# A low-rank FFN at the end of an eight-core fusion block: the first and last tile pairs computed in two column parts, and the text rows of the last product turned

### What does this kernel compute?

```python
def _L0_ffn_ref(x, U1, V1, b1, U2, V2, b2):
    B, S = (4, 1024)
    P = jnp.einsum('bsd,dr->bsr', x, U1)                      # 256 -> 64
    H = jax.nn.gelu(jnp.einsum('bsr,rf->bsf', P, V1) + b1)    # 64 -> 1024
    Q = jnp.einsum('bsf,fr->bsr', H, U2)                      # 1024 -> 64
    return jnp.einsum('bsr,rd->bsd', Q, V2) + b2              # 64 -> 256

h = h + _L0_attn_ref(_layernorm(h, axis=-1), Wq, bq, Wk, bk, Wv, bv, Wo, bo, orf)
h = h + _L0_ffn_ref(_layernorm(h, axis=-1), U1, V1, b1, U2, V2, b2)
```

### What does the change do?

The up products of the first two hidden tiles are made in two parts, columns 0 to 127 and 128 to 263, and the first part waits for the first part of `pr` alone. The GELUs of the first pair and of the last pair of tiles are each taken in two parts (12 GELUs in place of 8), and all down products are made in two parts, into two PSUM banks, so that each part has its own end and its own copy to `uT`. The last product of the 8 text rows is turned: `v2` is the stationary operand and the 8 token columns move, in two blocks of 128 outputs, so its result, its residual and its store have 128 partitions of 16 numbers instead of 8 rows of 256. GpSimd adds `b2` to these in that layout, from two new columns of the packed weights, and the host turns the rows back. The padding of `uT` is gone with its memset.

```diff
--- before.py
+++ after.py
@@ -59,7 +59,7 @@
 ORF_COLS = [("orf_pair", 128), ("norm_pair", 128)]
 QRY_COLS = [("WqT", 512), ("bq", 256)]
 OUT_COLS = [("WoT", 512), ("bo", 256)]
-REST_COLS = [("head_mask", 128), ("den_mask", 256), ("U1", 256), ("b1f", 8), ("b2f", 256), ("V1", 1024), ("U2", 512), ("V2", 256)]
+REST_COLS = [("head_mask", 128), ("den_mask", 256), ("U1", 256), ("b1f", 8), ("b2f", 256), ("b2_col", 2), ("V1", 1024), ("U2", 512), ("V2", 256)]
 
 TXT_V, TXT_Q, TXT_K = 0, 2 * TXT, 3 * TXT
 N2T = 2 * P + 2 * TXT
@@ -135,7 +135,7 @@
         wo, bor = halves(part(outw, OUT_COLS, "WoT")), part(outw, OUT_COLS, "bo")
         u1 = halves(part(restw, REST_COLS, "U1"))
         u2 = halves(part(restw, REST_COLS, "U2"), FT)
-        v1, v2, b1f, b2r, mask, den_mask = (part(restw, REST_COLS, n) for n in ("V1", "V2", "b1f", "b2f", "head_mask", "den_mask"))
+        v1, v2, b1f, b2r, b2_col, mask, den_mask = (part(restw, REST_COLS, n) for n in ("V1", "V2", "b1f", "b2f", "b2_col", "head_mask", "den_mask"))
 
 
         bkv = sb("bkv", [P, 2 * D])
@@ -201,14 +201,16 @@
         mv2 = sb("mv2", [P, TILES2, 2])
         ve2 = sb("ve2", [P, TILES2])
         p_raw = sb("p_raw", [P, N2])
-        yb = sb("yb", [P, TILES2, D])
+        yb = sb("yb", [P, TILES2 - 1, D])
         rs2 = sb("rs2", [P, TILES2])
         y2 = sb("y2", [P, TILES2, D])
         y2T = sb("y2T", [P, KD, N2])
         pr = sb("pr", [P, N2])
         act_ff = sb("act_ff", [P, FT, N2])
-        uT = sb("uT", [P, TILES2 * P])
-        res = sb("res", [P, TILES2, D])
+        uT = sb("uT", [P, N2])
+        res = sb("res", [P, TILES2 - 1, D])
+        yb_txt = sb("yb_txt", [P, KD, OWN_TXT])
+        res_txt = sb("res_txt", [P, KD, OWN_TXT])
 
 
         ps = ctx.enter_context(nc.psum_tensor("ps", [P, 8, 512], F32))
@@ -224,10 +226,15 @@
 
         KVT_BANK, DEN_BANK, NUM_BANK = [4, 5], 6, [4, 5]
         R_BANK, X2_BANK, P_BANK, ROOT_BANK = [1, 2, 0], [3, 6, 7], 4, 5
-        F_BANK, U_BANK, Y2_BANK = [1, 2, 0, 3, 6, 7, 4], 5, [2, 0, 3]
+        UPS = [(0, "first"), (1, "first"), (0, "last"), (1, "last"), (2, "all"), (3, "all"), (4, "all"), (5, "all"), (6, "all"), (7, "all")]
+        GELUS = [(0, "first"), (1, "first"), (0, "last"), (1, "last"), (2, "all"), (3, "all"), (4, "all"), (5, "all"),
+                 (6, "first"), (7, "first"), (6, "last"), (7, "last")]
+        F_BANK = {(0, "first"): 2, (1, "first"): 3, (0, "last"): 6, (1, "last"): 4, 2: 0, 3: 1, 4: 2, 5: 3, 6: 6, 7: 4}
+        U_BANK, Y2_BANK = {"first": 5, "last": 7}, [2, 0, 3]
         U1_BANK = 2
 
         FIRST_COLS, LAST_COLS = slice(0, P), slice(P, N2)
+        FF_COLS = {"first": FIRST_COLS, "last": LAST_COLS, "all": slice(0, N2)}
         p_first, p_last = ps[:, P_BANK, FIRST_COLS], ps[:, R_BANK[2], LAST_COLS]
         root_first, root_last = ps[:, ROOT_BANK, FIRST_COLS], ps[:, R_BANK[0], LAST_COLS]
 
@@ -301,6 +308,9 @@
         def slot(g):
             return RING if g == TXT_TILE else g % RING
 
+        def up_bank(i, part):
+            return F_BANK[i if part == "all" else (i, part)]
+
         def xT_chunk(c):
             return xT[:, KD * CHUNK * c:KD * CHUNK * (c + 1)]
 
@@ -346,9 +356,11 @@
             sp.dma_start(restw[:], rest_w).then_inc(rest_in, 16)
 
 
-            for t in range(TILES2):
+            for t in range(TILES2 - 1):
                 sp.wait_ge(fin_ready[t], 1)
-                sp.dma_start(out[t * P:t * P + ROWS2[t], :], res[0:ROWS2[t], t, :]).then_inc(out_stored, 16)
+                sp.dma_start(out[t * P:(t + 1) * P, :], res[:, t, :]).then_inc(out_stored, 16)
+            sp.wait_ge(fin_ready[TILES2 - 1], 1)
+            sp.dma_start(out[OWN_IMG:N2, :].rearrange("t (a n) -> (t a) n", n=KD * OWN_TXT), res_txt[:].rearrange("p k t -> p (k t)")).then_inc(out_stored, 16)
             sp.wait_ge(out_stored, 16 * TILES2)
 
         @block.gpsimd
@@ -361,7 +373,6 @@
             nc.gpsimd.memset(kphi[:, :, :, :, P:P + 1], KERNEL_EPS)
             nc.gpsimd.memset(qphi[:, :, N2:N2P], 1.0).then_inc(pads_set, 1)
             nc.gpsimd.memset(att[:, :, N2:TILES2 * P], 0.0)
-            nc.gpsimd.memset(uT[:, N2:TILES2 * P], 0.0)
             nc.gpsimd.memset(hb[:, TILES2 - 1, :], 0.0).then_inc(pool_set, 2)
 
             def rstd(e):
@@ -443,9 +454,12 @@
                 cols = group_cols(tiles)
                 pool.wait_ge(var2_ready, i + 1)
                 nc.gpsimd.tensor_tensor(rs2[:, cols], ve2[:, cols], mhalf[:, cols], ALU.pow).then_inc(rstd2_ready, 1)
-            for t in range(TILES2):
+            for t in range(TILES2 - 1):
                 pool.wait_ge(y_copied[t], 1)
                 nc.gpsimd.tensor_tensor(yb[:, t, :], y2[:, t, :], b2r, ALU.add).then_inc(yb_ready, 1)
+            pool.wait_ge(y2T_ready, TILES2)
+            by_token = b2_col.rearrange("p (k t) -> p k t", t=1).to_broadcast([P, KD, OWN_TXT])
+            nc.gpsimd.tensor_tensor(yb_txt[:], y2T[:, :, OWN_IMG:N2], by_token, ALU.add).then_inc(yb_ready, 1)
 
         @block.scalar
         def _(act):
@@ -587,10 +601,15 @@
             copy_p(FIRST_COLS, p_first, 1)
             copy_p(LAST_COLS, p_last, 2)
             act.wait_ge(rest_in, 16)
-            for i in range(FT):
-                act.wait_ge(ff_done, i + 1)
-                nc.scalar.activation(act_ff[:, i, :], ps[:, F_BANK[i % len(F_BANK)], 0:N2], ACT.Gelu_apprx_tanh,
+            def gelu(i, part):
+                up_of = (i, part) if (i, part) in UPS else (i, "all")
+                act.wait_ge(ff_done, UPS.index(up_of) + 1)
+                cols = FF_COLS[part]
+                nc.scalar.activation(act_ff[:, i, cols], ps[:, up_bank(*up_of), cols], ACT.Gelu_apprx_tanh,
                                      bias=b1f[:, FORDER[i]:FORDER[i] + 1]).then_inc(gelu_ready, 1)
+
+            for i, part_of in GELUS:
+                gelu(i, part_of)
 
         @block.vector
         def _(dve):
@@ -840,16 +859,18 @@
             scale_p(FIRST_COLS, root_first, 1)
             scale_p(LAST_COLS, root_last, 2)
 
-            dve.wait_ge(u_done, 1)
-            dve.wait_ge(pool_set, 2)
-            nc.vector.tensor_copy(uT[:, 0:P], ps[:, U_BANK, 0:P]).then_inc(u_ready, 1)
-            nc.vector.tensor_copy(uT[:, P:N2], ps[:, U_BANK, P:N2]).then_inc(u_ready, 1)
-
-            for t in range(TILES2):
-                r = ROWS2[t]
+            for i, part_of in enumerate(("first", "last")):
+                cols = FF_COLS[part_of]
+                dve.wait_ge(u_done, i + 1)
+                nc.vector.tensor_copy(uT[:, cols], ps[:, U_BANK[part_of], cols]).then_inc(u_ready, 1)
+
+            for t in range(TILES2 - 1):
                 dve.wait_ge(yb_ready, t + 1)
                 dve.wait_ge(y_done, t + 1)
-                nc.vector.tensor_tensor(res[0:r, t, :], ps[0:r, Y2_BANK[t], 0:D], yb[0:r, t, :], ALU.add).then_inc(fin_ready[t], 1)
+                nc.vector.tensor_tensor(res[:, t, :], ps[:, Y2_BANK[t], 0:D], yb[:, t, :], ALU.add).then_inc(fin_ready[t], 1)
+            dve.wait_ge(yb_ready, TILES2)
+            dve.wait_ge(y_done, TILES2)
+            nc.vector.tensor_tensor(res_txt[:], halves(ps[:, Y2_BANK[TILES2 - 1], 0:KD * OWN_TXT]), yb_txt[:], ALU.add).then_inc(fin_ready[TILES2 - 1], 1)
 
         @block.tensor
         def _(pe):
@@ -1222,28 +1243,48 @@
             spread_root(1)
             spread_root(2).then_inc(root_done, 1)
 
-            def up(i):
-                f, rows = FORDER[i], slice(RANK * (i % 2), RANK * (i % 2 + 1))
-                nc.tensor.matmul(ps[:, F_BANK[i % len(F_BANK)], 0:N2], v1[rows, f * P:(f + 1) * P], pr[rows, :], start=True, stop=True).then_inc(ff_done, 1)
-
-            def down(i):
-                side = i % 2
-                ins = nc.tensor.matmul(ps[RANK * side:RANK * (side + 1), U_BANK, 0:N2], u2[:, FORDER[i], :], act_ff[:, i, :],
-                                       start=i < 2, stop=i >= FT - 2, tile_position=(0, RANK * side))
-                if i == FT - 1:
-                    ins.then_inc(u_done, 1)
-
+            def up(i, part):
+                f, rows, cols = FORDER[i], slice(RANK * (i % 2), RANK * (i % 2 + 1)), FF_COLS[part]
+                nc.tensor.matmul(ps[:, up_bank(i, part), cols], v1[rows, f * P:(f + 1) * P], pr[rows, cols], start=True, stop=True).then_inc(ff_done, 1)
+
+            def down(i, part):
+                side, cols = i % 2, FF_COLS[part]
+                pe.wait_ge(gelu_ready, GELUS.index((i, part) if (i, part) in GELUS else (i, "all")) + 1)
+                return nc.tensor.matmul(ps[RANK * side:RANK * (side + 1), U_BANK[part], cols], u2[:, FORDER[i], :], act_ff[:, i, cols],
+                                        start=i < 2, stop=i >= FT - 2, tile_position=(0, RANK * side))
+
+            pe.wait_ge(pr_ready, 1)
+            up(0, "first")
+            up(1, "first")
             pe.wait_ge(pr_ready, 2)
-            for i in range(FT):
-                if i >= len(F_BANK):
-                    pe.wait_ge(gelu_ready, i - len(F_BANK) + 1)
```

(37 more changed lines are left out.)

### What did one profiled run look like?

The page is one execution under the profiler, slowest core; times in us unless marked ns, Lnnn a source line. Parts: engine busy times, 40 slices in busy tenths (PEclk is TensorE's granted clock), DMA queues, the critical chain, the costliest instruction groups (busy, mean ns, idle before and its releaser), DMA issues.

```text
span 72.0 us, 1842 instructions; the slowest of 8 cores (70.3 to 72.0 us)
## 1 busy us (share of the span) xinstructions
PE 64.9 (90%) x746; PEld 45.6 (63%) x746; DVE 38.1 (53%) x116; ACT 30.2 (42%) x57; POOL 30.3 (42%) x44
## 2 busy tenths in 40 slices
PE   4998499999999999998999999999989899799740
PEld 4992446667578887774879767774554588675410
DVE  2030654997599779872993234520178868300260
ACT  0433072204754836068317175445524506279000
POOL 7100140300820051099999999999800004940000
PEclk9999999999999999999999999999999999999999
DMA  0986998999963000000000000000000000000022
GB/s 9 302 153 69 335 256 169 369 425 407 276 182 55 0 0 0 9 0 0 0 9 0 0 0 9 0 5 0 9 0 0 0 0 0 9 0 0 0 78 72
DMA packets 2810, 5.77 MB, mean 80 GB/s; under 512 B 457, under 2 KB 1233, under 8 KB 2674
## 3 DMA queue, kind: packets, MB, share of 16 engines
q1 hardware_dynamic: 2464, 5.45, 25.3%
q0 software_dynamic: 48, 0.13, 1.3%
q10 hardware_dynamic: 290, 0.07, 0.4%
HBM read 5.38 MB, written 0.27 MB: 79 GB/s over the span
## 4 chain that ended last, share of the span: by engine, by line
PE 76%; DMA 9%; DVE 4%; ACT 3%; issue 3%; SPq 1%; DVEq 0%
PE ps L925 11%; PE ps L918 10%; DMA xT<-in_xcol 9%; PE ps L1012 7%; PE ps L878 5%; PE ps L1017 5%; PE ps L1051 5%; PE ps L1185 4%; PE ps L1231 4%; ACT kphi L503 3%; PE ps L1227 3%; PE ps L1155 2%; PE ps L968 2%; PE ps L1038 2%; DVE res L852 2%
## 5 line engine op out<-in xcount | busy, mean ns | idle before, releaser
L503 ACT ACTIVATE kphi<-ps 128x1024 f32<-128x1024 f32 x8 | 8.2, 1030 | 11.3 <-PE ps L1017 11.3
L371 POOL TENSOR_TENSOR rs<-vw,mhalf 128x2 f32<-128x2 f32 (+1 forms) x5 | 3.8, 751 | 16.4 <-DVE vw L663 16.4
L401 POOL TENSOR_TENSOR ksum<-ksum,kphi 128x1024 f32<-128x1024 f32 x4 | 9.0, 2253 | 0.6
L918 PE MATMUL ps<-wkv,xT 128*128 128x512 f32 x16 | 7.6, 598 | 0.0
L678 DVE SCALAR_TENSOR_TENSOR kvt<-ps,sc,bkv 128x512 f32<-128x512 f32 x8 | 5.8, 746 | 2.3 <-PE ps L925 2.2
L925 PE MATMUL ps<-wkv_parts,x_parts 128*128 128x512 f32 x24 | 6.7, 413 | 0.0
L1012 PE MATMUL ps<-orf,ks 32*128 32x128 f32 x128 | 5.8, 296 | 0.1
L1012 PEld LDWEIGHTS ps<-orf,ks 32*128 32x128 f32 x128 | 4.3, 185 | 2.3 <-issue 1.5
L878 PE MATMUL ps<-xT,tokw 128*128 128x256 f32 x16 | 4.3, 390 | 1.2 <-DMA xT<-in_xcol 1.2
L1017 PE MATMUL ps<-orfw,ksq 32*128 32x128 f32 x128 | 5.1, 273 | 0.0
L859 PE MATMUL ps<-ones 128*128 128x128 f32 x18 | 4.2, 430 | 1.0 <-POOL ones L356 1.0
(11 more groups left out here) (145 smaller groups left out, 123.5 us busy)
## 6 DMA issues: line engine op xcount, KB each, us to landing
restw<-in_rest_w SPq DMA_DIRECT2D x1, 1348.0 KB, 10.9
xT<-in_xcol SPq DMA_DIRECT2D x4, 256.0 KB, 7.9
xh<-in_xrow SPq DMA_DIRECT2D x4, 256.0 KB, 8.2
kvw<-in_kv_w SPq DMA_DIRECT2D x1, 512.0 KB, 3.6
qryw<-in_qry_w SPq DMA_DIRECT2D x1, 384.0 KB, 9.1
outw<-in_out_w SPq DMA_DIRECT2D x1, 384.0 KB, 7.9
out<-res SPq DMA_DIRECT2D x2, 128.0 KB
tokw<-in_tok_w SPq DMA_DIRECT2D x1, 129.5 KB, 3.5
```

The costliest lines, as they stand in the source:

```text
L371: nc.gpsimd.tensor_tensor(rs[:, cols], vw[:, 1, cols], mhalf[:, cols], ALU.pow).then_inc(rstd_ready, 1)
L401: nc.gpsimd.tensor_tensor(ksum[0:r], a, kphi[0:r, slot(g), :, :, 0:P], ALU.add).then_inc(ksum_ready, 2 if before == 1 else 1)
L503: nc.scalar.activation(by_pair, ps[0:r, S_BANK:S_BANK + PPH, 0:KD * P].rearrange("p j (k m) -> p j k m", k=KD), ACT.Exp).then_inc(phi_read ...
L918: ins = nc.tensor.matmul(ps[:, rotation_bank(e), 0:2 * D], halves(xT_chunk(c))[:, k, tile_cols(g)], wkv[:, k, :], start=k == 0, stop=k == ...
```

### How long did it take before?

| | us |
|---|---|
| time of the kernel before, median of 3 | 75.41 |
| its runs | 75.41, 75.41, 74.15 |
| the profiled execution: its own time | 74.03 |
| the profiled execution: span of the slowest core (core 7) | 72.0 |
| spans of the eight cores | 70.3 to 72.0 |
| mean granted TensorE clock of each core | 0.997 to 1.000 |

### What was predicted before the run?

Bound: the last ten microseconds, a serial chain paced mid-way by ScalarE's GELUs. Earlier start (0.7 us) and split cost (0.8) cancel; about 0.65 us remains behind; in sum 0.6 less, 74.03 to 73.4-73.5. Predicted 73.5 us, 72.9 to 74.7.

### Did it help?

New time over old: 0.9907, so faster.

| | before | after |
|---|---|---|
| median of 20 runs each, us | 74.41 | 73.76 |
| ratio after / before | | 0.9907, 95% interval 0.9880 to 0.9935 |
| profiled execution, spans of the cores | 70.3 to 72.0 | 70.4 to 72.4 |
| core 7: from the start of `pr` to the end of the span | 72.0 - 61.79 = 10.21 | 71.6 - 62.46 = 9.14 |
| the same, mean of the eight cores | 9.91 | 9.22 |

A forecast was written before the change was run, and what follows sets the result against it.

The forecast's parts named there:

- The first GELU starts 0.7 us earlier: Front of the FFN chain: first up pair needs only pr's first part, so the first GELU starts near 62.65, not 63.36.
- Eight half GELUs for four whole ones cost ScalarE 0.8 us: ScalarE's GELU block: a half takes about 0.29 us, a split one 0.58 instead of 0.385, 0.8 us more over four.
- Behind the GELUs: Last downs 0.2 us less, first part of uT copied meanwhile: first last-product at about 66.9 instead of 67.54.
- The tail: Turned text rows take 0.41 us off VectorE; SyncE issues stores 0.46 us apart, so nearly nothing more reaches the end.
- The way to the other side: Half GELUs at 0.36 us, half downs behind, text store late: 0.6 us lost on ScalarE, 0.3 at store; 74.4 us.
- The other two parts of the fear: TensorE's 16 half downs fall behind as well; the text store's small pieces land late, 0.3 us lost at the store.

### Why was the prediction right, and where one of its steps was not?

**The outcome.** Forecast were 73.5 us and a gain of 0.6 us against the profiled execution's 74.03. Measured were 73.76 against 74.41 us, 0.65 us less by the medians and 0.69 us by the ratio (0.9907, 0.9880 to 0.9935). The base of 74.03 was one execution, 0.38 us below the later median; that the forecast time still came within 0.3 us of the measured one says less than the gain does. The main cause: the serial chain of the FFN (up products, GELUs, down products, copies to `uT`, last products, residuals, stores) became shorter at both ends, by about a third of a microsecond each, after the price of the split. All times here and below are counted from when VectorE begins the first part of `pr`, mean of the eight cores. At the front the first up products and with them the first GELUs no longer wait for the second part of `pr`; with this part alone (and the text rows turned) the chain ended 0.29 us earlier than in the kernel before (9.62 against 9.91 us). At the back the first 128 columns are gathered while the last GELUs still run; with this part alone (and the text rows turned) the end came 0.33 us earlier (9.58). Together 9.22, 0.69 us earlier. At the first residual, which no store disturbs, the three gains (front alone, back alone, both) are 0.33, 0.36 and 0.69 us. The times of the two partial kernels (ratios 0.9930 and 0.9911, intervals about half a per cent to each side) lie on the same side but do not separate them; the sizes rest on the traces, where eight cores agree within 0.03 us as far as the residuals.

**The first GELU starts 0.7 us earlier.** Right in kind, 0.64 us in size: it started 0.93 us after `pr` began, not 1.57. Of this 0.42 us come from the first up product, which starts at 0.34 instead of 0.76, and 0.22 us from the half products, after whose start the first GELU follows in 0.59 instead of 0.81 us.

**Eight half GELUs for four whole ones cost ScalarE 0.8 us.** This term was sized too large. The estimate came from copies of 256 and 128 columns (0.38 and 0.28 us). The block of GELUs grew from 3.08 to 3.70 us, by 0.62. With one pair of tiles split instead of two it took 3.39, so each split pair of tiles costs 0.31 us. That is nearly the whole profit of the early start: last GELU at 4.62 after `pr` began, 4.65 before. The prediction had the earlier start and the longer block cancel, and they do. This is also why each end of the change alone is worth only a third of a microsecond: the front gains 0.64 and pays 0.31.

**Behind the GELUs.** Forecast was a first last-product at 66.9 instead of 67.54 on core 7, 0.64 us earlier; measured 0.69. Before, the first copy to `uT` came 0.75 us behind the last GELU, since it waited for the last down products of all 264 columns. Now it starts level with the end of the last GELU, because the GELUs that it needs ended two half GELUs earlier. A little of this is lost again: the first last-product starts 0.43 us after the copy does, 0.35 us before, because the half downs of the second part still stand ahead of it on TensorE.

**The tail.** Here the result was as forecast and the reason was not. It was said that the turned text rows would bring nearly nothing, because SyncE issues the three stores one behind the other, 0.46 us apart (their starts lie 0.43 us apart in the mean). They brought nothing at the end: turned alone, the last residual ended 0.33 us earlier and the chain at 9.94 instead of 9.91 us; with the splits kept and the rows turned back, it ended at 9.20 instead of 9.22. The step that failed is this reason: it took the issues, one behind the other, for what holds the end. With the text store taken off that queue and issued from ScalarE's, 0.32 us earlier, the mean end came 0.12 us earlier instead of 0.3, and this much is the spread of three cores: on the other five the ends lie at 9.09 to 9.14 us in the changed kernel and at 9.07 to 9.14 with the store moved. With the store moved the end was also the same with the rows turned or not (9.10 and 9.09). The earlier issued text store landed at the same moment, 8.76 against 8.78 us on one core.

What the runs show in its place: wherever the trace has the text store's landing (five kernels), the span ends 0.38 us after it; and issued from ScalarE's queue that store's first piece moves at about 8.0 us, whether the issue starts at 6.86 (rows turned, 7.98) or at 7.18 (rows turned back, 8.02), while the 256 KB of the image rows move from 7.1 to 8.2 us. So the end goes with the image rows' stores: with all three stores on SyncE's queue it came 2.89 to 2.95 us after the first store's issue began, in six kernels, and 2.8 us in the two with the text store moved. What makes the text store wait, the data on the DMA engines or the preparation of the stores ahead of it, stays open: no run made the image rows' stores smaller.

The Trainium skill, in "DMA: Bandwidth & Descriptors", section "Specifications", puts the smallest transfer that runs at line rate at 512 B and says that smaller ones are read, modified and written. The turned text store has pieces of 64 B; with the text rows turned back (8 pieces of 1 KB) the chain ended at 9.20 us, with them turned at 9.22, so at 8 KB in all the trace shows no price for it.

The Trainium skill, in "DMA: Bandwidth & Descriptors", section "Anatomy of one DMA — SWDGE (gpsimd) path", has about 2 us fixed for a DMA and says that most of it is the receipt of the last write. These stores are issued by another path, and here it is otherwise: of 2.47 us on one core from the first issue (68.77) to the last landing (69.64 + 1.6 = 71.24), 0.8 pass before bytes move, 1.3 while they move, and about 0.4 after.

**The way to the other side.** The fear was half GELUs at nearly the pace of whole ones (0.36 us). Whole ones took 3.08 / 8 = 0.385 us; with eight halves and four whole in 3.70, a half took (3.70 - 4 x 0.385) / 8 = 0.27 us. At 0.36 the block would have been 0.7 us longer and the gain gone. The other two parts of the fear did not come either. The half downs kept up: the last of them ended 5.12 us after `pr` began, against 5.36 for the last whole one before. And the small pieces of the text store did not land late enough to move the end, as told above.

### What carries over to other kernels?

In a serial chain whose middle engine runs without a gap, splitting a step at its two ends pays where it starts that engine earlier or lets the work behind it begin while it still runs, and the price is the added fixed part of each instruction: here 0.31 us for a pair of tiles against 0.64 us of earlier start. Split only the first and the last pair: a split in the middle would have the price, and this case gives no reason to expect a profit, though no run here tried it. A small last residual that ends earlier was worth nothing here, where larger stores were issued ahead of its own and still moved; and where cores reach a stage at different times, measure from an event at its start on each core and take the mean.

### What did the runs show that was not expected?

- An 8 KB store issued 0.32 us earlier, on a queue of its own, landed at the same time (8.76 and 8.78 us after `pr` began), while 256 KB of the same core's stores were moving: it waited 1.11 us from its issue to its first piece, and 0.83 us when it was issued 0.32 us later on the same queue (there as 8 pieces of 1 KB).
- On the clock that starts with `pr` the eight cores agree within 0.03 us for seven microseconds, and then spread by up to 0.5 us in the last two (ends 9.09 to 9.53 with the change, 9.71 to 10.18 before). The spread comes after the data: with the change the last piece has moved at 8.33 to 8.40 us on every core, and from there to the end it takes 0.74 to 1.20 us.
- TensorE's 16 half downs (32 records) took 2.35 us without a wait for a GELU between them, and the eight whole ones (16 records) 2.62 us, of which three waits of 0.18 us for GELUs. Without these waits the whole ones took about 2.62 - 3 x 0.18 = 2.08 us, an estimate, so the halves with twice the weight loads cost TensorE about 0.27 us more. Most of it was hidden behind ScalarE: what shows is the first last-product, which starts 0.08 us later after the first copy than before.
